# Attention kernel: turned maxima in the scores' banks, scores two blocks ahead, and another order of the maximum matmuls in a step

### Which function is being tuned?

```python
tokens = concatenate([P, mem_tok, x], axis=1)
q, k, v = split(tokens @ Wqkv_attn.T, 3)          # to heads: (B, 16, N, 16)
scores = einsum('bhnd,bhmd->bhnm', q, k) / sqrt(16)
scores = where(causal, scores, -1e9)
attn = softmax(scores, axis=-1)
o = einsum('bhnm,bhmd->bhnd', attn, v)
```

### What was edited?

The turn is taken out of the ring of the three maximum banks, which now holds the 120 maxima of a unit alone, and takes one of the two double banks of the scores, at the start of steps 8 and 23. The scores are computed two blocks ahead of the values instead of one (`AHEAD`), and the exponentials with them. The places of the maxima are fixed: in every step two maximum matmuls stand between the two score pairs, none between the second score pair and the values, and two behind the values. The counts of the semaphores follow.

```diff
--- before.py
+++ after.py
@@ -186,60 +186,62 @@
 
 
 MAX_BANKS = 3
-
-
-
-TURN_LAG = 4
-MAX_CYCLE = []
-for _ti in range(HALVES):
-    _n = [(0, _ti, m) for m in range(len(MAX_CHUNKS[_ti]))]
-    _turn = (-1, 1, None) if _ti == 0 else (0, 0, None)
-    MAX_CYCLE += _n[:TURN_LAG] + [_turn] + _n[TURN_LAG:]
-MAX_CYCLE += [None] * (-len(MAX_CYCLE) % MAX_BANKS)
-
-
-def max_rank(entry):
-
-    return len(MAX_CHUNKS[0]) * entry[1] + entry[2] + 1
-
+MAX_CYCLE = [(ti, m) for ti in range(HALVES) for m in range(len(MAX_CHUNKS[ti]))]
+assert len(MAX_CYCLE) % MAX_BANKS == 0
 
 
 BLOCK_LIST = [(ti, s) for ti in range(HALVES) for s in range(len(EXP_BLOCKS[ti]))]
 CLEARED = {b: PAIR * n for n, b in enumerate(b for b, (ti, s) in enumerate(BLOCK_LIST) if EXP_BLOCKS[ti][s][2])}
 CLEARED_UNIT = PAIR * len(CLEARED)
+
+
+AHEAD = 2
+
+TURN_STEP = {1: len(EXP_BLOCKS[0]) - AHEAD - 3, 0: BLOCKS_UNIT - AHEAD - 5}
+
+TURN_LAG = 1
 PLACES = 3
-TURNED_AHEAD = 3
+
+
+def score_slots():
+
+    slots = []
+    for b in range(BLOCKS_UNIT):
+        for ti in range(HALVES):
+            if TURN_STEP[ti] == b:
+                slots.append(("turn", 1 - ti, ti, None))
+        slots += [("scores", (b + AHEAD) // BLOCKS_UNIT, (b + AHEAD) % BLOCKS_UNIT, pair) for pair in range(GROUP // PAIR)]
+    return slots
+
+
+SLOTS = score_slots()
+assert len(SLOTS) % 2 == 0
+SLOT_OF = {x[0:1] + x[2:]: i for i, x in enumerate(SLOTS)}
 
 
 def pair_cut(e):
 
-    entry = MAX_CYCLE[e]
-    return bool(entry and entry[2] is not None and entry[2] % 2)
+    return MAX_CYCLE[e][1] % 2 == 1
 
 
 def max_schedule():
-
-
-    places = PLACES * len(BLOCK_LIST)
-    turn_at = PLACES * (len(EXP_BLOCKS[0]) - 1 - TURNED_AHEAD)
-    done = len(MAX_CYCLE) * turn_at // places
-    start = len(MAX_CYCLE) + TURN_LAG + 1 - done
+    places, n = PLACES * BLOCKS_UNIT, len(MAX_CYCLE)
+    start = n - n * (TURN_STEP[1] - TURN_LAG) // BLOCKS_UNIT
     start -= pair_cut(start)
-    order = [(0, e) for e in range(start, len(MAX_CYCLE))] + [(1, e) for e in range(start)]
-    n = len(order)
-    cuts = [n * i // places for i in range(places + 1)]
-    cuts = [c - (0 < c < n and pair_cut(order[c][1])) for c in cuts]
+    order = [(0, e) for e in range(start, n)] + [(1, e) for e in range(start)]
+    cuts = [0]
+    for b in range(BLOCKS_UNIT):
+
+        for share in (1, 1, 2):
+            c = (n * b + n * share // 2) // BLOCKS_UNIT
+            cuts.append(c - (0 < c < n and pair_cut(order[c][1])))
     return start, [order[a:b] for a, b in zip(cuts, cuts[1:])]
 
 
 MAX_START, MAX_PLACES = max_schedule()
 
-TURN_BLOCK = {}
-for _p, _entries in enumerate(MAX_PLACES):
-    for _c, _e in _entries:
-        if MAX_CYCLE[_e] and MAX_CYCLE[_e][2] is None:
-            TURN_BLOCK[(_c + MAX_CYCLE[_e][0], MAX_CYCLE[_e][1])] = _p // PLACES
-assert sorted(TURN_BLOCK) == [(0, 1), (1, 0)]
+TURN_FIRST = len(MAX_CHUNKS[0]) + 3
+assert TURN_FIRST < MAX_START
 
 
 def build(nc, xT, WqkvT, param0, PT, WaT, mix_w0, ffw0, cols0, x_tile, out_tile):
@@ -459,9 +461,12 @@
 
         sc_ps = [ps[:, 2 * n:2 * n + 2, :] for n in range(2)]
         mx_ps = [ps[:, 4 + n, :] for n in range(MAX_BANKS)]
-        chunk_ps = {c[1:]: mx_ps[e % MAX_BANKS] for e, c in enumerate(MAX_CYCLE) if c}
-        nt_ps = [chunk_ps[(ti, None)] for ti in range(HALVES)]
+        chunk_ps = {c: mx_ps[e % MAX_BANKS] for e, c in enumerate(MAX_CYCLE)}
+        nt_ps = [sc_ps[SLOT_OF[("turn", ti, None)] % 2][:, 0, :] for ti in range(HALVES)]
         po_ps = ps[:, 7, :]
+
+        def score_ps(b, pair):
+            return sc_ps[SLOT_OF[("scores", b, pair)] % 2]
 
 
         N_PROJ = {"q": 2, "kx": 2, "vx": HEADS // GROUP, "km": 2, "vm": HEADS // GROUP}
@@ -849,7 +854,7 @@
                     first = EXP_BLOCKS[ti][s][1]
                     for pair in range(GROUP // PAIR):
                         n = 2 * b + pair
-                        pool.wait_ge(exp_done, EXP_UNIT * u + n + 1 + 2)
+                        pool.wait_ge(exp_done, EXP_UNIT * u + n + 1)
                         pool.sem_inc(diagonal_ready, 1)
                         p_t = probs[:, n % NP_SLOTS, :, first:first + P]
                         nc.gpsimd.affine_select(out=p_t, in_=p_t, compare_op=ALU.is_ge, fill=0.0, base=0,
@@ -1026,25 +1031,8 @@
             pe.wait_ge(general_ready, 1)
 
             def max_entry(cycle, par, e):
-
-                if MAX_CYCLE[e] is None:
-                    return
-                back, ti, m = MAX_CYCLE[e]
-                at = e - MAX_BANKS
-                if MAX_CYCLE[at] is None:
-                    at -= MAX_BANKS
-                before = MAX_CYCLE[at]
-                its_cycle = cycle - (at < 0)
-                if before[2] is None:
-
-                    pe.wait_ge(negT_copied, HALVES * (its_cycle + before[0]) + before[1] + 2)
-                else:
-
-                    pe.wait_ge(max_taken, MAX_UNIT * its_cycle + max_rank(before) + MAX_BANKS)
-                if m is None:
-                    turn_max(cycle + back, ti)
-                else:
-                    take_max(par, ti, m)
+                pe.wait_ge(max_taken, MAX_UNIT * cycle + e + 1)
+                take_max(par, *MAX_CYCLE[e])
 
             def take_max(par, ti, m):
                 hl, qt, _, first, w, _ = MAX_CHUNKS[ti][m]
@@ -1053,27 +1041,39 @@
                 nc.tensor.matmul(chunk_ps[(ti, m)][:, 0:w], q_stack[par][rows, hl // 2, q0:q0 + P], k_stack[par][rows, hl // 2, first:first + w],
                                  start=True, stop=True).then_inc(max_ready, 1)
 
+            def slot_free(u, i, last=False):
+
+                i -= 2
+                if last and i >= 0 and SLOTS[i][:3] == ("turn", 1, 0):
+                    i -= 2
+                kind, after, x, pair = SLOTS[i]
+                of = u + after - (i < 0)
+                if kind == "turn":
+                    pe.wait_ge(negT_copied, HALVES * of + x + 2)
+                else:
+                    pe.wait_ge(exp_done, EXP_UNIT * of + 2 * x + pair + 1)
+
             def turn_max(u, ti):
 
-                half = HALVES * u + ti
+                if u is not None:
+                    slot_free(u, SLOT_OF[("turn", ti, None)])
+                half = HALVES * (0 if u is None else u + 1 - ti) + ti
                 pe.wait_ge(neg_ready, 2 * half + 2)
                 for qt in range(TILE // P):
                     mm = nc.tensor.transpose(nt_ps[ti][0:2 * GROUP, qt * P:(qt + 1) * P], neg[:, qt, :, :].rearrange("p h c -> p (h c)"), ident[:, :])
                 mm.then_inc(negT_ready, 1)
 
-            def scores(u, par, b, pair):
+            def scores(of, par, b, pair):
 
                 ti, s = BLOCK_LIST[b]
                 k, first, _ = EXP_BLOCKS[ti][s]
-                n = 2 * b + pair
                 if s == 0 and pair == 0:
 
-                    pe.wait_ge(neg_stored[ti], 16 + 16 * N_NEG * (u + 1))
-                pe.wait_ge(exp_done, EXP_UNIT * u + n + 1)
+                    pe.wait_ge(neg_stored[ti], 16 + 16 * N_NEG * (of + 1))
                 at = min(first, TILE - FAST)
                 for e in range(PAIR):
                     rows = slice(HEAD_ROWS * e, HEAD_ROWS * (e + 1))
-                    dst = sc_ps[n % 2][:, e, :]
+                    dst = score_ps(b, pair)[:, e, :]
                     q0 = ti * TILE
                     mm = nc.tensor.matmul(dst[:, at:TILE], k_stack[par][rows, pair, k * P:(k + 1) * P],
                                           q_stack[par][rows, pair, q0 + at:q0 + TILE], start=True, stop=True)
@@ -1087,7 +1087,7 @@
                 if diagonal:
                     pe.wait_ge(cleared, CLEARED_UNIT * u + CLEARED[b] + PAIR)
                 else:
-                    pe.wait_ge(exp_done, EXP_UNIT * u + 2 * b + 2 + 2)
+                    pe.wait_ge(exp_done, EXP_UNIT * u + 2 * b + 2)
                 if s == 0:
                     pe.wait_ge(o_copied, HALVES * u + ti + 1)
                 for hl in range(GROUP):
@@ -1111,15 +1111,17 @@
                                 pe.wait_ge(unit_loaded[1 - par], 16 * N_UNIT * (v + 1 + par))
                                 loaded = True
                             max_entry(u + 1, 1 - par, e)
-                        elif MAX_CYCLE[e] == (-1, 1, None):
-                            turn_max(u, 1)
 
                 for b in range(BLOCKS_UNIT):
+                    if b == TURN_STEP[1]:
+                        turn_max(u, 1)
+                    if b == TURN_STEP[0] and not last:
+                        turn_max(u, 0)
                     for pair in range(GROUP // PAIR):
-                        if b + 1 < BLOCKS_UNIT:
-                            scores(u, par, b + 1, pair)
-                        elif not last:
-                            scores(u + 1, 1 - par, 0, pair)
+                        after, x = divmod(b + AHEAD, BLOCKS_UNIT)
+                        if not (after and last):
+                            slot_free(u, SLOT_OF[("scores", x, pair)], last)
```

(35 more changed lines are left out.)

### What does the profiler show before the change?

One profiled execution on the slowest core, in us unless ns is written; L12 is line 12 of the kernel. 1 busy time (PEld: TensorE's weight loads), 2 busy tenths in 40 slices (PEclk: granted clock), 3 DMA queues, 4 the chain that ended last, 5 costly groups with the idle time before them and its releaser, 6 DMA issues. The chain is left out here.

```text
span 2759.8 us, 47593 instructions
## 1 busy us (share of the span) xinstructions
PE 2535.7 (92%) x14606; PEld 1570.7 (57%) x14606; DVE 1741.7 (63%) x3522; ACT 1567.5 (57%) x2211; POOL 207.3 (8%) x302
## 2 busy tenths in 40 slices
PE   7999999989889898998989999998988999999998
PEld 4557863333333333333333333788887888888886
DVE  3556577878788787787878886477763343234342
ACT  3335615756666666665757777766664444344442
POOL 4220000000000000000000003000000000000000
PEclk9999977999999999999999999999999999999999
DMA  4558861110111110111101111211104000000000
GB/s 164 206 206 284 283 243 57 62 58 9 58 62 62 59 55 12 62 62 59 61 10 58 62 61 32 74 53 46 53 31 161 23 23 8 15 23 23 23 15 8
DMA packets 105069, 201.78 MB, mean 73 GB/s; under 512 B 10338, under 2 KB 56674, under 8 KB 96482
## 3 DMA queue, kind: packets, MB, share of 16 engines
q1 hardware_dynamic: 104868, 199.31, 20.8%
HBM read 114.84 MB, written 83.90 MB: 72 GB/s over the span
## 5 line engine op out<-in xcount | busy, mean ns | idle before, releaser
L1424 ACT ACTIVATE probs<-ps 128x1024 f32<-128x1024 f32 (+3 forms) x960 | 856.1, 937 | 378.0 <-PE ps L1078 377.5
L1764 DVE TENSOR_REDUCE cmax<-ps 128x1 f32<-128x512 f32 (+4 forms) x1408 | 729.8, 570 | 185.2 <-PE ps L1053 162.8
L1053 PE MATMUL ps<-k_stack,q_stack 64*128 64x512 f32 (+4 forms) x1920 | 603.7, 434 | 110.6 <-DVE cmax L1764 63.9
L1053 PEld LDWEIGHTS ps<-k_stack,q_stack 64*128 64x128 f32 x1920 | 286.2, 192 | 479.3 <-DVE cmax L1764 309.1
L1095 PE MATMUL ps<-probs,v_aug 128*32 128x512 f32 (+3 forms) x3840 | 484.4, 577 | 1.4 <-POOL probs L855 1.1
L1078 PE MATMUL ps<-q_stack,k_stack 64*128 64x512 f32 (+2 forms) x1920 | 402.6, 425 | 27.4 <-issue 20.5
L1761 DVE CUSTOM_DVE_ANT_0 masked<-ps,mask_qk 128x512 bf16<-128x512 f32 x512 | 332.0, 685 | 82.8 <-PE ps L1053 82.8
L1078 PEld LDWEIGHTS ps<-q_stack,k_stack 64*128 64x128 f32 x1920 | 186.5, 190 | 231.2 <-ACT probs L1424 167.3
L1235 PE MATMUL ps<-a_hi,ffw_rest 128*128 128x512 f32 x640 | 252.0, 394 | 0.3 <-PEq L1262 0.3
L1235 PE MATMUL ps<-a_lo,ffw_rest 128*128 128x512 f32 x640 | 249.1, 389 | 0.0
L1589 ACT ACTIVATE full<-ps,cols 128x512 f32<-128x512 f32 x128 | 88.3, 690 | 281.5 <-PE ps L1235 281.5
(11 more groups left out here) (224 smaller groups left out, 3110.5 us busy)
## 6 DMA issues: line engine op xcount, KB each, us to landing
k_stack<-k_hi SPq DMA_DIRECT2D x32, 544.0 KB
v_aug<-v_aug SPq DMA_DIRECT2D x16, 1088.0 KB
ffw_in<-ffw SPq DMA_DIRECT2D x8, 1408.0 KB, 8.7
ffw_hi<-ffw_hi_st SPq DMA_DIRECT2D x8, 1408.0 KB, 4.8
ffw_lo<-ffw_lo_st SPq DMA_DIRECT2D x8, 1408.0 KB, 5.7
k_stack<-k_lo SPq DMA_DIRECT2D x16, 544.0 KB
v_aug<-vx_st SPq DMA_DIRECT2D x32, 256.0 KB, 3.4
v_aug<-vm_st SPq DMA_DIRECT2D x32, 256.0 KB, 3.8
```

The source lines that it names most:

```text
L1053: nc.tensor.matmul(chunk_ps[(ti, m)][:, 0:w], q_stack[par][rows, hl // 2, q0:q0 + P], k_stack[par][rows, hl // 2, first:first + w], start= ...
L1424: nc.scalar.activation(probs[:, n % NP_SLOTS, :, first:TILE], sc_ps[n % 2][:, :, first:TILE], ACT.Exp, scale=SCALE).then_inc(exp_done, 1)
L1764: nc.vector.tensor_reduce(dst, chunk, AX.X, ALU.max).then_inc(max_taken, 1)
```

### What were the times without the change?

| | before |
|---|---|
| median of 3 runs | 2758.23 us (2755.54 to 2760.89) |
| the profiled execution, its own time | 2761.56 us |
| its span | 2759.8 us |
| TensorE matmul (PE) busy | 2535.7 us, 92% |
| VectorE (DVE) busy | 1741.7 us, 63% |
| ScalarE (ACT) busy | 1567.5 us, 57% |
| GpSimd (POOL) busy | 207.3 us, 8% |
| mean granted TensorE clock | 0.972 |

### Did it help?

Change in run time: +3.0%.

The changed kernel takes 2840.40 us (median of 4 runs, 2836.16 to 2846.07) against 2757.73 us before: a ratio of 1.0298, with a 95% interval of 1.0284 to 1.0312. It is slower by 82.7 us, 3.0%.

What follows compares the result with a forecast made beforehand. TensorE's in-order stream was taken to bound the attention, stretched by the fourth maximum's wait for its bank. Losses of 2.0 and 1.2 us less 0.4 us give 2.8 us a unit, 45 us over 16 units: 2803 us, range 2755 to 2830.

Steps and rivals of the forecast that it cites:

- The forecast of the direction and of the mechanism: Attention stage: every step gets the order of the 2.94 us step, with its 0.33 us VectorE wait; slower, chance 0.75.
- Steps that had both score pairs ahead of the second pair of maxima (2.69 us): Attention: about 8 of a unit's 30 steps go to the 2.94 us order, losing 0.25 us each, 2.0 us.
- Steps that had both pairs of maxima ahead of the values, led by a narrow pair: Attention: a full or diagonal pair leads instead; about 7 steps lose 0.17 us, 1.2 us a unit in all.
- The turned maxima: Attention: they leave the maxima's banks and fall into the wait for VectorE; credited with a gain of 0.4 us.
- Scores two blocks ahead: Attention: claimed to bring little, as exponentials rarely hold TensorE; no size given.
- The case for a gain: Attention: the 0.33 us wait goes in every step; 17 steps at 2.69 us save 57 us, 2701 us; faster 0.17.

### Why the direction was right and the size too small

**The main cause.** The change is 82.7 us slower because it puts the first pair of maximum matmuls of every step between the two score pairs, with the second score pair and the values behind it. With that place alone undone the kernel took 2766.25 us, 74 us less than the changed kernel. With the fixed places of the maxima alone put into the kernel before, that took 2865.10 us, 107 us slower, some of it at a lower granted clock (0.961 against 0.972). The change itself left the clock at 0.972 and TensorE's work as it was (2533.2 us busy against 2535.7 us); its waits for VectorE in front of the maxima went from 98.1 to 186.2 us.

**How it works.** Three banks hold the maxima, so the fourth maximum of two neighbouring pairs can't start until VectorE has read the first. In the changed kernel's timeline 1.28 us pass from the start of a full pair behind the values (at 1015.31 us) to the start of that fourth maximum (at 1016.59). In the changed order it has one score pair and one maximum to do meanwhile, and stands for 0.32 us; the second score pair, 0.58 us up to the values, comes behind. With both score pairs ahead of the wait a full step took 2.70 us, not 2.93. Nothing behind the waiting maximum started in any of the timelines, though the second score pair was independent of it. The Trainium skill, "PSUM — Partial Sum Buffer", section "Engine vs sequencer instructions", says that matmuls start and complete in program order. These timelines agree, and the price here is the 0.32 us. The Trainium skill's "Perfetto Trace Analysis", section "Optimization Strategy", reads the same gap repeated on the engine that should be saturated as a possible sign of too few buffers. Here the gap of 0.31 to 0.32 us stands in full step after full step, and with both score pairs moved ahead of it a full step shows no bare wait, with the banks as they were.

**The forecast of the direction and of the mechanism held.** It took a step of the kernel before that happened to have the new order (2.94 us) and one with both score pairs ahead of the second pair of maxima (2.69 us), and said that every step would become the former. Full steps after take 2.93 to 2.98 us.

**The size missed: 45 us forecast, 82.7 us measured, outside the range of 2755 to 2830 us.** The sum was 2.8 us a unit of 30 steps. The steps of the two traces, side by side by their place in a unit (0 to 29, medians, each from one group of values to the next), give 5.5 us. Of the three terms the first held, the second was put at half its size, and the third had the wrong sign. Each of these two misses is worth 1.2 us a unit, some 20 us over 16 units.

- *Steps that had both score pairs ahead of the second pair of maxima (2.69 us)*: 2.0 us a unit were forecast, for 8 steps; the eight full steps with that order (0 to 5, 19 and 20) lost 2.05 us. Held.
- *Steps that had both pairs of maxima ahead of the values, led by a narrow pair*: 1.2 us a unit were forecast, 7 steps at 0.17 us, a price taken from one pair of 400-wide maxima. Seven steps had a narrow pair in the lead. Six of them (13, 16, 18, 24, 26 and 28) lost 2.4 us together; the seventh stands among the steps around the turns, below. A 16-wide pair in the lead was worth four times the price. Before, with one in the lead, the timeline of TensorE reads (start us, us, engine line op out<-in xcount; L1078 are scores, L1053 maxima, L1095 values):

```profile
1062.34 1.06 PE L1095 MATMUL ps<-probs,v_aug 128*32 128x512 f32 x8
1063.33 0.50 PE L1078 MATMUL ps<-q_stack,k_stack 64*128 64x512 f32 x2
1063.67 0.17 PE L1053 MATMUL ps<-k_stack,q_stack 64*128 64x16 f32 x2
1063.70 0.48 PE L1078 MATMUL ps<-q_stack,k_stack 64*128 64x512 f32 x2
1064.01 0.62 PE L1053 MATMUL ps<-k_stack,q_stack 64*128 64x512 f32 x2
1064.57 1.06 PE L1095 MATMUL ps<-probs,v_aug 128*32 128x512 f32 x8
```

  That is a step of 2.23 us without a bare wait. In the changed order the 16-wide pair of this half comes behind a diagonal pair and waits 0.70 us, and its step takes 2.97 us. So the places 16 and 18 of a unit went from 2.23 us to 2.94 and 2.93 us. With the maxima of the changed kernel shifted by one pair, so that narrow pairs lead again, the time fell by 29 us with the places unchanged: which pair leads is a cause of its own beside the place.
- *The turned maxima*: a gain of 0.4 us a unit was forecast, as the turn would fall into the wait. It failed: the steps around the two turns (6 to 12, 21 and 22), with as many matmuls after as before, lost 0.8 us a unit. In the turn's step of the changed kernel the bare wait is indeed gone, but the step is longer and not shorter, 3.13 us beside 2.98 us for the step before it (steps 22 and 21), for the turn lasts 0.60 us, and all four maxima of a step stand beside it. Before, a turn took up an entry among the maxima, and its two steps took 2.31 and 2.44 us with the turn and a single pair of maxima each; the steps with a turn now take 3.17 and 3.13 us with the turn and two pairs. With the first pair's place undone and the turn left in the scores' bank, the same steps still lost 0.4 us a unit, so about half of this loss is not the place's.

The seven steps that are left, put at nothing, lost 0.2 us a unit together.

**Scores two blocks ahead** were said to bring little. With that alone taken back the changed kernel took 2842.74 us against 2840.40 us, no difference beyond the spread of the runs.

**The case for a gain** was that the wait of 0.33 us would go in every step. It stayed at 0.32 us behind full pairs, and is 0.62 us in the mean behind diagonal ones (109.1 us in 175 waits).

**What stays open.** With the place undone, 8 us (0.3%) of loss remain. The second score pair of a turn's step then waits 9.2 us in all for ScalarE's copy out of the turn's bank, which is of that size; but in the profiled execution the attention as a whole is no longer than before (1311.0 us from the first values to the last, 1311.4 us before), so it is not shown that the 8 us come from there, and the turn alone put back was not tried. Once in every unit of the changed kernel a step around a turn is 0.35 us longer, with a wait put down to VectorE: in every second unit step 6 takes 3.32 instead of 2.98 us, in the others step 23 takes 3.35 instead of 2.99 us. Over 16 units that is 5 to 6 us, and its cause is open.

### What carries over to other kernels?

In one in-order stream, independent work placed behind a wait is held up by it, and the same work placed ahead fills it: here a full step went from 2.93 to 2.70 us when one score pair moved from behind the wait to ahead of it. So put independent matmuls between the first use of a buffer ring and the use that must wait for its reader. Price an order from every size that takes part: the step was set by what the reader had to reduce first, and a 16-wide pair in the lead was worth 0.7 us where a 400-wide one was worth 0.17. Before fixing a drifting interleave, look at which item meets which place: here a fixed, even split put diagonal pairs, whose banks come free last, behind the values in 12 steps of 30, where they are waited for. With the maxima shifted by one pair against the steps the changed kernel took 29 us less.

### What did the runs show of the hardware that was not expected?

A bank filled by a diagonal pair of maxima comes free later than one filled by a plain pair, and the delay lies ahead of the reduction. Two starts of VectorE in the changed kernel, both out of idleness, the first behind a plain pair that TensorE started at 1015.31 us and the second behind a diagonal one started at 1018.24 us:

```profile
1015.84 2.48 DVE L1772 TENSOR_REDUCE cmax<-ps 128x1 f32<-128x512 f32 x4 [1.34 <-PE ps L1041]
...
1018.93 0.69 DVE L1769 CUSTOM_DVE_ANT_0 masked<-ps,mask_qk 128x512 bf16<-128x512 f32 x1 [0.60 <-PE ps L1041]
1019.54 0.08 DVE L1769 DVE_READ_ACCUMULATOR2_ANT cmax<- 128x1 f32 x1
```

The plain reduction starts 0.53 us after its matmul and takes 0.62 us (2.48 us for four); the masked one starts 0.69 us after its matmul and takes 0.69 us with its accumulator's read. The fourth maximum starts 1.28 us after the plain pair and 1.44 us after the diagonal one, 0.16 us later, as much as the reduction starts late. The bare wait differs by more, 0.70 against 0.32 us, because the third maximum, which stands ahead of the wait, is 16 wide there (0.17 us) and 512 wide here (0.39 us). The masked reduction is an instruction of its own kind, and the kernel has VectorE raise a semaphore ahead of each one; whether either is the reason was not tried.
